# An attention layer with a ternary linear on one core: q and k projected transposed, rotated by swapping PSUM banks, and moved into 64-row groups by DMA

## The chip, the cores and the metric

One core of one Trainium2 chip. The metric is device time in microseconds of one execution; a kernel's time is the median of its runs. TensorE, VectorE, ScalarE, GpSimd and SyncE (SP) each run their own queue in program order and wait on semaphores; matmuls write to PSUM banks of 512 float32 columns.

## The reference

For each of 8 batches of 256 tokens and 256 channels, with 16 heads of 16 channels:

```
h = layernorm(x);  q, k, v = split(h @ w_qkv + b_qkv)            # per head: 16 + 16 + 16
q = q*cos + rotate_half(q)*sin;  k = k*cos + rotate_half(k)*sin   # tables by token, 8 frequencies
score = softmax(where(causal, q k^T / 4, -9e15))
x = x + (score v) @ w_o + b_o
x = x + layernorm(x) @ ternary(w_f)^T + b_f
```

Everything is float32 in and out.

## The kernel before

A batch passes through steps that four sequences of a *turn* share: z (normalise, project q, k and v, rotate), a (bring q and k into the form for scores, score them, take the maxima), b (scores transposed, exponentials, causal mask, values) and c (attention output, residual, second norm, ternary linear). `turn(z, a, b, c)` lists each engine's steps by hand; three turns stand before a hardware loop of three passes with two turns each, two turns behind it. The loop makes z of a ninth, empty batch too.

Accuracy comes from splitting float32 into a high float32r part and the rest (low). `qk_project` (L846 for the bias, L825 for six matmuls of 512 columns, for each half `t` of the tokens) puts tokens on partitions and q and k in columns. VectorE multiplies by the tables (`rope_products`, L655 and L660), GpSimd and VectorE add (`rope_sum`, L320), ScalarE writes high parts twice (`high_parts`, L490, L492) and VectorE and GpSimd the low ones (`low_parts`, L326, L328), which gives each head 64 columns: q as high, low, high and k as high, high, low, then strip masks and ones. `qk_transpose` (L876) turns these on TensorE, 32 transposes a batch in eight steps, and `qkt_copy` (L499 on ScalarE seven times, L681 on VectorE once) takes them out of PSUM into `q_t` and `k_t`, where each head has 64 partitions.

`scores(a, m)` has six steps. Each starts when the maxima of the step before are taken, adds a triangular mask to two banks (L892) and multiplies (L898); `maxima` (L689) then reduces both banks. The maxima of a batch are split, transposed by TensorE, copied out by ScalarE and put by two DMAs (L355, 16 KB each) into two rows of `q_t`, so that `scores_t` (L925) yields scores less their maximum, keys on partitions. ScalarE takes exponentials (`exps`, L508), GpSimd masks (`causal`, L409), TensorE forms the values and the row sums (`values`, L948), ScalarE copies them (`o_copy`), TensorE transposes (`o_transpose`, L958), VectorE divides (`normalise_attention`, L705, L707). Then four transposes (`attn_transpose`, L791), a float32 projection of eight matmuls (`attn_project`, L967), the residual and statistics on VectorE, deviation on GpSimd (`deviation2`), the second normalisation (L561), four transposes, the ternary linear (L967) and the output. Matmuls of zeros keep TensorE busy at the start and in the last turns (`busy_start`, `busy_end`).

Of the kernel before, what the change touches and what calls it, by code (L numbers as in the profile page):

```python
# [41 lines left out]
P = 128  # L42
# [10 lines left out]
VW = 32  # L53
FILLS = 3 * G
BIAS_LOW = 32
# [4 lines left out]
BELOW = PROD + 2  # L60
STRIP_MASK = -2.0 ** 53
MEMSETS = 16

TAB_COS, TAB_SIN = 0, HD
TAB = HD + 2 * HD
C_TAB, C_ID, C_MASK, C_END = 0, T * TAB, T * TAB + P, T * TAB + 2 * P

def do(seq, step, *args):

    if seq:
        step(seq, *args)

def first(seq):

    return seq if seq and isinstance(seq.pair, int) and seq.c == 0 else None

def final(seq):  # L80

    return seq if seq and isinstance(seq.pair, int) and seq.c == B - 1 else None

class Seq:

    def __init__(self, c, pair=0):
        self.c, self.pair, self.slot = c, pair, c % 2

    def number(self):
        return self.pair * 2 + self.c

    def count(self, per, n):

        least = per * self.c + n
        if isinstance(self.pair, int):
            return least
        assert least > 0
        return self.pair * (2 * per) + least  # L100

    def slot_count(self, per, n):

        least = per * (self.c // 2) + n
        if isinstance(self.pair, int):
            return least
        assert least > 0
        return self.pair * per + least

def wait(eng, sem, value):

    if not isinstance(value, int) or value > 0:
        eng.wait_ge(sem, value)

def wait_apart(eng, sem, value, passed):

    wait(eng, sem, value)  # L120
    if not isinstance(value, int):
        eng.sem_inc(passed, 1)
# [10 lines left out]
def layer_kernel(nc, x, w_qkv, b_qkv, w_o, b_o, w_f, b_f, consts, out):  # L133
    ctx = ExitStack()
    with ctx:
# [8 lines left out]
        tab = const[:, C_TAB:C_ID].rearrange("p (t n) -> p t n", t=T)  # L144
        ident = const[:, C_ID:C_MASK]
        ident_bf = sb("ident_bf", [P, P], BF16)
        ident_r = sb("ident_r", [P, P], F32R)
        swap_bf = sb("swap_bf", [P, P], BF16)
        tri_bf = sb("tri_bf", [P, 4, STRIP], BF16)
        wqkv = sb("wqkv", [P, C, 3 * D])  # L150
# [13 lines left out]
        bias = sb("bias", [BIAS_LOW + 1, 3 * D])  # L164
        bias_h = sb("bias_h", [BIAS_LOW + 1, QK], F32R)
        bias_rows = sb("bias_rows", [BIAS_LOW + 1, QK], F32R)
        linear_bias = sb("linear_bias", [P, 2, D])
        qkv_bias = sb("qkv_bias", [P, 3 * D])
        ones_r = sb("ones_r", [BIAS_LOW + 1, P], F32R)

        xs = sb("xs", [P, B + 1, T, D])
# [7 lines left out]
        rope_c = sb("rope_c", [P, T, QK])  # L179
        rope_s = sb("rope_s", [P, T, QK])  # L180
        roped = sb("roped", [P, T, H, 2, HD])
        q_parts = sb("q_parts", [P, T, H, ROWS], F32R)
        k_parts = sb("k_parts", [P, T, H, ROWS], F32R)
        q_t = [sb(f"q_t{i}", [P, PAIRS, S], F32R) for i in range(2)]
        k_t = [sb(f"k_t{i}", [P, PAIRS, S], F32R) for i in range(2)]
        v = [sb(f"v{i}", [P, T, H, VW]) for i in range(2)]
        neg_max = sb("neg_max", [P, T, 2, PAIRS])
        max_parts = sb("max_parts", [P, T, 2, 2, PAIRS], F32R)
        max_t = sb("max_t", [2 * H, S])

        probs = [sb(f"probs{i}", [P, FILLS // 2, 512]) for i in range(2)]
        o_t = [sb(f"o_t{i}", [P, 2, 512]) for i in range(2)]
# [25 lines left out]
        consts_in, w_in = sem("consts_in"), sem("w_in")  # L218
        wqkv_in = [sem(f"wqkv_in{c}") for c in range(C)]
        bias_in, v_bias_in, linear_bias_in = sem("bias_in"), sem("v_bias_in"), sem("linear_bias_in")  # L220
        x_in = [sem(f"x_in{i}") for i in range(3)]
        memsets = sem("memsets")
        zeros_made = sem("zeros_made")
        dve_passed, pool_passed = sem("dve_passed"), sem("pool_passed")
# [3 lines left out]
        bias_h_made, bias_made = sem("bias_h_made"), sem("bias_made")  # L228
# [10 lines left out]
        rope_made = [sem(f"rope_made{t}") for t in range(T)]  # L239
        high_made = sem("high_made")  # L240
        low_made = [sem(f"low_made{t}") for t in range(T)]
        v_made = sem("v_made")
        qkt_ps = sem("qkt_ps")
        qkt_act, qkt_dve = sem("qkt_act"), sem("qkt_dve")
# [4 lines left out]
        max_rows = [sem(f"max_rows{i}") for i in range(2)]  # L249
# [17 lines left out]
        LOOPS = (B - 2) // 2  # L267

        def turns(eng, turn):

            turn(Seq(0), None, None, None)
            turn(Seq(1), Seq(0), None, None)
            turn(Seq(2), Seq(1), Seq(0), None)
            with eng.Fori(0, LOOPS) as pair:
                for u in range(2):
                    turn(Seq(3 + u, pair), Seq(2 + u, pair), Seq(1 + u, pair), Seq(u, pair))
            turn(None, None, Seq(B - 1), Seq(B - 2))
            turn(None, None, None, Seq(B - 1))
# [17 lines left out]
        qkt_banks = [a0_ps, a1_ps, *score_ps]  # L296
        QKT_ACT = (0, 1, 2, 3, 4, 6, 7)
        QKT_DVE = (5,)

        ot_banks = [c_ps, pv_ps]  # L300

        def wait_qkt_evacuated(eng, s, n):

            copied, mine = (qkt_act, QKT_ACT) if n in QKT_ACT else (qkt_dve, QKT_DVE)
            wait(eng, copied, s.count(len(mine), mine.index(n) + 1))

        def wait_qkt_of_last(eng, s, n):

            copied, mine = (qkt_act, QKT_ACT) if n in QKT_ACT else (qkt_dve, QKT_DVE)
            wait(eng, copied, s.count(len(mine), mine.index(n) + 1 - len(mine)))  # L310

        def rope_sum(a, eng, t):

            wait(eng, rope_mul, a.count(2, t + 1))
            wait(eng, low_made[t], a.count(1, 0))
            for half in range(2):
                dst = roped[:, t, :, :, half * HALF:(half + 1) * HALF].rearrange("p h w i -> p (h w) i")
                cos = rope_c[:, t, half * D:(half + 1) * D].rearrange("p (n i) -> p n i", i=HALF)
                sin = rope_s[:, t, half * D:(half + 1) * D].rearrange("p (n i) -> p n i", i=HALF)
                last = eng.tensor_tensor(dst, cos, sin, ALU.add)  # L320
            last.then_inc(rope_made[t], 1)

        def low_parts(a, eng, t):

            wait(eng, high_made, a.count(2, t + 1))
            eng.tensor_tensor(q_parts[:, t, :, HD:2 * HD], roped[:, t, :, 0, :],  # L326
                              q_parts[:, t, :, 0:HD].bitcast(F32), ALU.subtract)
            eng.tensor_tensor(k_parts[:, t, :, 2 * HD:PROD], roped[:, t, :, 1, :],  # L328
                              k_parts[:, t, :, 0:HD].bitcast(F32), ALU.subtract).then_inc(low_made[t], 1)
# [4 lines left out]
        def _(sp):  # L334
# [7 lines left out]
            for i, b in enumerate((b_o, b_f)):  # L342
                sp.dma_start(linear_bias[:, i, :],
                             b.rearrange("(a n) -> a n", a=1).to_broadcast([P, D])).then_inc(linear_bias_in, 16)
# [19 lines left out]
            def turn(z, a, b, c):  # L364
                do(b, move_maxima)
                do(c, store)
# [715 lines left out]
```

## Time and profile before

| | |
|---|---|
| runs, median of 3 | 258.67 us (257.92 to 263.96) |
| the profiled execution | 259.46 us, its span 257.6 us |
| busy: TensorE, VectorE, ScalarE, GpSimd | 217.2, 179.2, 125.3, 110.8 us |
| mean granted clock of TensorE | 0.973 |

Spans go from the first to the last instruction. Busy times count an engine's own instructions, so an engine can be busy and off the path, or idle and on it.

### The profile page before, as it was taken

The numbers are of one execution on the slowest core, as the hardware profiler recorded it, in microseconds if no ns is written. First come the engines' busy times: TensorE is split into PE (matmuls) and PEld (weight loads), VectorE is DVE, ScalarE is ACT, GpSimd is POOL, SyncE is SP. The second block draws the span as 40 slices with busy tenths as digits, with TensorE's granted clock in tenths as the row PEclk, the third lists the DMA queues.
The fourth block names the chain that finished last, engine by engine and source line by source line (L and its number), as shares of the span: only waits on it lengthen the run. The fifth ranks groups of instructions, "written<-read, shape, count | busy, mean of one in ns | idle before, by whom it ended". The sixth has DMA issues, their size and how long they took to land.

```text
span 257.6 us, 5946 instructions
## 1 busy us (share of the span) xinstructions
PE 217.2 (84%) x2061; PEld 160.9 (62%) x2064; DVE 179.2 (70%) x399; ACT 125.3 (49%) x244; POOL 110.8 (43%) x201
## 2 busy tenths in 40 slices
PE   0485885995989998999899989998999898869864
PEld 0243753863776687678766967796779675546533
DVE  1848588699968796888778777868786877311151
ACT  3503611747373936485648555755656561354100
POOL 2604122168118903881386148515841691093030
PEclk9999799999999999999999999999999999986997
DMA  6950000000000010001000000100010001000101
GB/s 220 280 176 0 0 3 1 5 3 3 3 5 3 4 41 8 0 0 43 3 0 31 14 0 0 41 5 0 0 41 5 0 0 45 5 3 0 41 0 41
DMA packets 6105, 6.88 MB, mean 27 GB/s; under 512 B 427, under 2 KB 5675, under 8 KB 6092
## 3 DMA queue, kind: packets, MB, share of 16 engines
q1 hardware_dynamic: 5804, 5.92, 7.3%
q10 hardware_dynamic: 288, 0.79, 0.8%
q8 instruction: 8, 0.13, 0.2%
q14 instruction: 5, 0.04, 0.1%
HBM read 4.34 MB, written 2.10 MB: 25 GB/s over the span
## 4 chain that ended last, share of the span: by engine, by line
PE 47%; DVE 32%; issue 10%; ACT 4%; POOL 3%; DMA 2%; DVEq 1%; POOLq 0%; ACTq 0%
DVE neg_max L689 13%; PE c_ps L967 13%; PE a_ps L825 8%; PE score_ps L898 4%; PE scoret_ps L925 4%; PE pv_ps L948 4%; PE score_ps L892 3%; DVE xn L561 3%; PE a_ps L876 3%; PE c_ps L791 3%; POOL rstd L401 2%; DVE x L734 2%; DVE stats L567 2%; ACT probs L508 2%; DMA xs<-in_L_attn_x 2%
## 5 line engine op out<-in xcount | busy, mean ns | idle before, releaser
L508 ACT ACTIVATE probs<-scoret_ps 128x512 f32<-128x512 f32 x96 | 52.5, 603 | 40.7 <-PE scoret_ps L925 40.5
L689 DVE TENSOR_REDUCE neg_max<-score_ps 128x2 f32<-128x512 f32 (+1 forms) x96 | 61.4, 680 | 6.3 <-PE score_ps L898 6.2
L409 POOL TENSOR_SCALAR_AFFINE_SELECT probs<-probs 128x256 f32<-128x256 f32 (+1 forms) x96 | 48.1, 520 | 14.8 <-ACT probs L508 14.0
L399 POOL TENSOR_SCALAR rstd<-mean_var 128x2 f32<-128x2 f32 x17 | 3.3, 192 | 102.9 <-DVE mean_var L570 102.9
L925 PE MATMUL scoret_ps<-q_t,k_t 64*128 64x256 f32 (+1 forms) x256 | 26.4, 306 | 6.7 <-ACT probs L508 6.6
L948 PE MATMUL pv_ps<-probs,v 128*32 128x128 f32 (+1 forms) x512 | 26.7, 339 | 0.0
L925 PEld LDWEIGHTS scoret_ps<-q_t,k_t 64*128 64x128 f32 x256 | 18.5, 192 | 12.8 <-ACT probs L508 9.2
L898 PE MATMUL score_ps<-k_t,q_t 64*128 64x128 f32 (+1 forms) x256 | 25.6, 299 | 0.0
L892 PE MATMUL score_ps<-tri_bf,ident_bf 64*128 64x128 bf16 (+1 forms) x96 | 15.4, 239 | 9.6 <-DVE neg_max L689 8.1
L499 ACT CAST q_t<-a_ps 128x512 fp32r<-128x512 f32 x16 | 9.4, 588 | 26.2 <-PE a_ps L876 26.2
L892 PEld LDWEIGHTS score_ps<-tri_bf,ident_bf 64*128 64x128 bf16 x96 | 5.5, 94 | 23.0 <-DVE neg_max L689 17.7
L948 PEld LDWEIGHTS pv_ps<-probs,v 128*32 128x32 f32 x512 | 14.1, 111 | 8.7 <-issue 0.8
L320 POOL TENSOR_TENSOR roped<-rope_c,rope_s 128x256 f32<-128x256 f32 x18 | 12.8, 732 | 15.5 <-DVE rope_s L660 15.5
L747 DVE TENSOR_TENSOR xs<-c_ps,x_bias 128x512 f32 (+1 forms) x8 | 5.5, 692 | 19.6 <-PE c_ps L967 19.6
L967 PE MATMUL c_ps<-wf_t,xn_t 128*128 128x256 f32 x64 | 18.5, 440 | 0.0
L655 DVE TENSOR_TENSOR rope_c<-a_ps,const 128x512 f32<-128x512 f32 x18 | 12.3, 685 | 8.9 <-PE a_ps L825 8.9
L898 PEld LDWEIGHTS score_ps<-k_t,q_t 64*128 64x128 f32 x256 | 18.0, 188 | 0.2
L490 ACT CAST q_parts<-roped 128x512 fp32r<-128x512 f32 x16 | 10.1, 631 | 16.5 <-POOL roped L320 14.1
L825 PE MATMUL a_ps<-wqk_h,xn_h 128*128 128x512 f32 x36 | 16.6, 462 | 0.0
L561 DVE TENSOR_SCALAR xn<-xs,mean_var,rstd 128x256 f32 (+1 forms) x18 | 9.0, 540 | 10.6 <-POOL rstd L401 10.6
L526 ACT COPY o_t<-pv_ps 128x512 f32<-128x512 f32 x16 | 9.5, 591 | 12.9 <-PE pv_ps L948 12.9
L967 PEld LDWEIGHTS c_ps<-wf_t,xn_t 128*128 128x128 f32 x64 | 13.6, 221 | 3.5 <-ACT xn_t L521 0.3
(114 smaller groups left out, 491.9 us busy)
## 6 DMA issues: line engine op xcount, KB each, us to landing
xs<-in_L_attn_x SPq DMA_DIRECT2D x8, 256.0 KB, 7.8
out_y<-xs SPq DMA_DIRECT2D x8, 256.0 KB, 2.2
wqkv<-in_L_attn_w_qkv ACTq DMA_DIRECT2D x2, 384.0 KB, 4.8
qkv_bias<-in_L_attn_b_qkv SPq DMA_DIRECT2D x1, 384.0 KB, 6.8
wo<-in_L_attn_w_o SPq DMA_DIRECT2D x1, 256.0 KB, 6.8
wf<-in_L_ffn_weight SPq DMA_DIRECT2D x1, 256.0 KB, 7.3
q_t<-max_t SPq DMA_DIRECT2D x16, 16.0 KB
const<-in_consts SPq DMA_DIRECT2D x1, 176.0 KB, 4.9
```

The lines of the kernel that those rows point to most:

```text
L320: last = eng.tensor_tensor(dst, cos, sin, ALU.add)
L409: nc.gpsimd.affine_select(out=blk, in_=blk, compare_op=ALU.is_ge, fill=0.0, base=0, pattern=[[0, blk.shape[1]], [1, P]], channel_multiplie ...
L508: nc.scalar.activation(probs[n // 6][:, n % 6, :], scoret_ps[n % 2][:], ACT.Exp).then_inc(exp_done, 1)
L561: last = nc.vector.tensor_scalar(dst[:, t], src[t], mv[:, t, 0:1], rs[:, 1, t:t + 1], ALU.subtract, ALU.mult)
L655: nc.vector.tensor_tensor(rope_c[:, t].rearrange("p (n i) -> p n i", i=HD), src[:].rearrange("p (n i) -> p n i", i=HD), spread(tab[:, t, T ...
L689: nc.vector.tensor_reduce(neg_max[:, t, r, pairs.start:pairs.stop], score_ps[r][:].rearrange("p (h k) -> p h k", k=keys), AX.X, ALU.max, n ...
L825: last = mm(dst, xpart[:, c, toks], wpart[:, c, :], start=start, stop=c == C - 1 and xpart is xn_l)
L892: mm(diagonal, (ident_bf if i == r else swap_bf)[rows, :], tri_bf[rows, 0:len(pairs), :], start=i == 0, stop=False, skip_group_check=True)
L898: last = mm(dst[:, i * keys:(i + 1) * keys], q_t[a.slot][rows, u, t * P:(t + 1) * P], k_t[a.slot][rows, u, 0:keys], start=False, stop=u == ...
L925: last = mm(dst[:, i * width:(i + 1) * width], k_t[b.slot][rows, u, t * P:(t + 1) * P], q_t[b.slot][rows, u, t * P:S], start=True, stop=True)
L948: last = mm(pv_ps[VW * i:VW * (i + 1), base + t * P:base + S], v[b.slot][:, t, 4 * g + i, :], src, start=t == 0, stop=t == 1)
L967: last = mm(c_ps[:, cols], src_t[:, c, t * P:(t + 1) * P], w[:, c, :], start=c == 0, stop=c == C - 1)
```

## The change

The host permutes the columns of w_qkv and its bias: q and k come as four groups of 128 columns, by side of the rotation (first or second half of a head's channels) and by q or k. `qk_project` now has the weights stationary, so channels lie on partitions and tokens in columns; the first sides go to one bank and the second to another, so that a rotation takes its other half from the other bank. The bias is added in the products on VectorE. `high_parts` and `low_parts` write one tile `parts`, and twelve DMAs a batch on SP's queue, from 64 partitions to 8 each, bring the parts into `qk_rows`, of which there are three (`SLOTS`). The transposes and their copies are gone. Constant rows come by DMA once for each slot. The factor 1/4 moves into the exponential.

The turns are written out (the loop over `n` is Python's), with five sequences, the last, d, for residual, second norm and ternary linear of the batch that had its attention projected a turn before. The zero matmuls of the last turns are gone. For batches 0 and 1, z is written out ahead of the turns.

```diff
-LOOPS = (B - 2) // 2 ... with eng.Fori(0, LOOPS) as pair: ...
+SLOTS = 3
+TURNS = B + 4
         def rope_sum(z, eng, s):
+            wait(eng, rope_mul, 2 * z + 2)
+            wait(eng, low_made[s], z)
+            eng.tensor_tensor(roped[:, s], rope_c[:, s], rope_s[:, s], ALU.add if s else ALU.subtract).then_inc(rope_made[s], 1)
         def low_parts(z, eng, s):
+            wait(eng, high_made, 2 * z + s + 1)
+            eng.tensor_tensor(parts[:, s, 1:3, :], roped[:, s], parts[:, s, 0:4:3, :].bitcast(F32),
+                              ALU.subtract).then_inc(low_made[s], 1)
# SP
+            def move_rows(z, s):
+                wait(sp, high_made, 2 * z + s + 1)
+                wait(sp, scoret_done, FILLS * (z - SLOTS + 1))
+                for part, of in enumerate((slice(0, 4, 3), slice(0, 3, 2), slice(1, 4, 2))):
+                    if part == 1:
+                        wait(sp, low_made[s], z + 1)
+                    for r in range(2):
+                        at = ROWS * r + HD * part + HALF * s
+                        sp.dma_start(qk_rows[z % SLOTS][at:at + HALF].bitcast(F32),
+                                     parts[ROWS * r:ROWS * (r + 1), s, of, :].bitcast(F32)).then_inc(rows_in[z % SLOTS], 16)
+            for n in range(TURNS):
                 do(b, move_maxima)
+                do(z, move_rows, 0)
+                do(z, move_rows, 1)
+                if n == 0:
+                    late_loads()
+                do(d, store)
# GpSimd, for n in range(1, TURNS); late is z from n = 2 on
                 do(c, causal, 4)
+                do(d, deviation2)
                 do(c, causal, 5)
+                do(d, add_bias2)
                 do(b, causal, 0)
+                do(late, rope_sum, pool, 0)
                 do(b, causal, 1)
+                do(late, rope_sum, pool, 1)
+                do(late, low_parts, pool, 0)
                 do(b, causal, 2)
+                do(c, add_bias)
+                do(b, causal, 3)
+                do(valid(n + 2), deviation)
# ScalarE
+            def high_parts(z, s):
+                wait(act, rope_made[s], z + 1)
+                if z > 0:
+                    wait(act, rows_in[(z - 1) % SLOTS], slot_count(z - 1, 16 * MOVES))
+                nc.scalar.copy(parts[:, s, 0:4:3, :], roped[:, s]).then_inc(high_made, 1)
+                nc.scalar.copy(max_t[:], a1_ps[0:2 * H, 0:S]).then_inc(maxt_made, 1)     # in max_t_copy
                 do(c, exps, 4)
                 do(c, o_copy, 0)
+                do(b, max_t_copy)
                 do(c, exps, 5)
+                do(b, exps, 0)
+                do(d, xn2_t_copy)
+                do(c, o_copy, 1)
+                do(b, exps, 1)
+                do(late, high_parts, 0)
+                do(late, high_parts, 1)
+                do(b, exps, 2)
                 do(c, attn_t_copy)
+                do(b, exps, 3)
+                do(valid(n + 1), xn_high)
# VectorE
+                for w in range(2):                                                        # in rope_products(z, s)
+                    src = qk_banks[s][:, w * S:(w + 1) * S]
+                    bias = qk_bias[:, 2 * s + w:2 * s + w + 1]
+                    nc.vector.scalar_tensor_tensor(rope_c[:, s, w], src, bias, cos, ALU.add, ALU.mult)
+                    last = nc.vector.scalar_tensor_tensor(rope_s[:, 1 - s, w], src, bias, sin, ALU.add, ALU.mult)
+                do(b, split_maxima)
+                do(a, maxima, 0)
+                do(d, residual)
+                do(a, maxima, 1)
+                do(late, rope_products, 0)
+                do(d, second_normalise)
+                do(a, maxima, 2)
+                do(late, rope_products, 1)
+                do(a, maxima, 3)
+                do(late, v_copy)
+                do(late, low_parts, dve, 1)
+                do(valid(n + 1), first_normalise)
+                do(a, maxima, 4)
                 do(c, normalise_attention, 0)
                 do(c, normalise_attention, 1)
+                do(d, output)
+                do(a, maxima, 5)
+                do(valid(n + 1), xn_low)
+                do(valid(n + 2), first_statistics)
# TensorE
+            def qk_project(z, s):
+                if s == 0:
...
+                    wait(pe, v_made, z)
+                    wait(pe, maxt_made, z - 1)
+                for w in range(2):
+                    cols = slice((2 * s + w) * P, (2 * s + w + 1) * P)
+                    dst = qk_banks[s][:, w * S:(w + 1) * S]
+                    for c in range(C):
+                        for xpart, wpart in ((xn_h, wqk_h), (xn_h, wqk_l), (xn_l, wqk_h)):
+                            last = mm(dst, wpart[:, c, cols], xpart[:, c, :], ...
+                    wait(pe, rows_in[a % SLOTS], slot_count(a, 16 * MOVES))               # in scores, m == 0
+                do(c, scores_t, 4)
+                do(a, scores, 0)
+                do(c, values, 0)
+                do(c, values, 1)
+                do(b, maxima_transpose)
+                do(late, qk_project, 0)
+                do(c, scores_t, 5)
+                do(a, scores, 1)
+                do(late, qk_project, 1)
+                do(d, xn2_transpose)
+                do(b, scores_t, 0)
+                do(a, scores, 2)
                 do(c, values, 2)
                 do(c, values, 3)
+                do(late, v_project)
+                do(d, ternary_linear)
+                do(b, scores_t, 1)
+                do(a, scores, 3)
                 do(c, o_transpose)
+                do(b, scores_t, 2)
+                do(a, scores, 4)
                 do(c, attn_transpose)
+                do(b, scores_t, 3)
+                do(a, scores, 5)
                 do(c, attn_project)
+                do(valid(n + 1), xn_transpose)
```

## Rows read from the trace of the kernel before

**Rows 1.** The page's chain that ended last, shares of the span by engine

```profile
PE 47%; DVE 32%; issue 10%; ACT 4%; POOL 3%; DMA 2%; DVEq 1%; POOLq 0%; ACTq 0%
```

**Rows 2.** Windows, a steady turn and the tail: us, busy by engine (x instructions), PEclk, DMA

```profile
149.58:174.51 24.93, 23.59 (x251) 18.43 (x250) 19.97 (x46) 15.00 (x30) 12.87 (x22) 1.00 0.03 12
...
224.20:257.60 33.40, 24.90 (x163) 15.48 (x162) 7.23 (x18) 9.33 (x17) 10.94 (x19) 0.84 0.05 16
```

**Rows 3.** The chain that ended last, in order of time: start us, us, what

```profile
57.73 0.66 DVE rope_s L660 x2
...
68.23 1.41 PE a_ps L825 x12
...
153.47 1.21 DVE neg_max L689 x2
...
154.73 0.39 PE score_ps L892 x4
155.12 0.40 PE score_ps L898 x8
...
156.03 1.59 PE a_ps L825 x6
157.62 0.44 PE c_ps L791 x4
158.06 0.43 PE scoret_ps L925 x4
158.49 0.79 PE pv_ps L948 x16
...
161.17 0.29 PE score_ps L892 x4
161.46 0.29 PE score_ps L898 x4
...
162.00 1.94 PE c_ps L967 x8
...
168.78 0.26 DVE rsum L705
...
169.06 0.44 DVE attn L707
...
171.69 1.80 PE c_ps L967 x8
...
225.35 0.71 PE scoret_ps L925 x8
226.06 1.08 ACT probs L508 x2
```

**Rows 4.** Windows, that turn, PE and PEld busy: first line L876 alone, then L846

```profile
149.58:174.51 24.93, 3.38 (x33) 2.96 (x32) 1.00 0.03 12
...
149.58:174.51 24.93, 0.83 (x2) 0.37 (x2) 1.00 0.03 12
```

**Rows 5.** Groups by line and shape in that turn: busy us, mean ns | idle before

```profile
L409 POOL TENSOR_SCALAR_AFFINE_SELECT probs<-probs 128x512 f32<-128x512 f32 x4 | 2.8, 726 | 0.3 <-ACT probs L508 0.3
...
L424 POOL TENSOR_TENSOR x_bias<-x,linear_bias 128x512 f32<-128x512 f32 x1 | 1.3, 1320 | 0.0
...
L490 ACT CAST q_parts<-roped 128x512 fp32r<-128x512 f32 x2 | 1.3, 635 | 0.0
...
L561 DVE TENSOR_SCALAR xn<-xs,mean_var,rstd 128x256 f32 x2 | 0.7, 410 | 1.2 <-POOL rstd L401 1.2
```

**Rows 6.** SP's timeline (start, us); then a window: last columns DMA share, GB/s

```profile
95.65 1.30 SPq L355 DMA_DIRECT2D q_t<-max_t  x2
...
97.58:98.04 0.46, 0.46 (x4) 0.40 (x3) 0.41 (x2) 0.46 (x2) 0.01 (x1) 1.00 0.12 36
```

**Rows 7.** Windows at the start: an idle TensorE, then its granted clock (PEclk)

```profile
21.40:24.10 2.70, 0.00 (x1) 0.00 (x0) 2.67 (x6) 1.77 (x4) 1.62 (x2) 1.00 0.00 0
24.90:28.40 3.50, 3.19 (x22) 3.00 (x21) 1.95 (x7) 1.01 (x2) 0.21 (x2) 0.51 0.00 0
```

More of the change, by code:

```diff
@@ L54 @@
 FILLS = 3 * G
-BIAS_LOW = 32
+SLOTS = 3
+MOVES = 12
 EPS = 1e-5
@@ L59, with valid, do, slot_count @@
 STRIP = 64
-BELOW = PROD + 2
 STRIP_MASK = -2.0 ** 53
[L62 to L108, printed above, removed]
+BELOW = PROD
+MAXROW = PROD + S // STRIP - 1
+ROWS_IN = MAXROW + 2
+MEMSETS = 2 + SLOTS
+C_ID, C_MASK, C_COS, C_SIN, C_END = 0, P, 2 * P, 2 * P + S, 2 * P + 2 * S
+def valid(n):
+    return n if 0 <= n < B else None
+def do(b, step, *args):
+    if b is not None:
+        step(b, *args)
 def wait(eng, sem, value):
-    if not isinstance(value, int) or value > 0:
+    if value > 0:
         eng.wait_ge(sem, value)
[L117 to L122, printed above, removed]
+def slot_count(b, per, n=None):
+    return per * (b // SLOTS) + (per if n is None else n)
 def spread(ap, axis, n):
@@ L265, in layer_kernel, with batches @@
         y_out = sem("y_out")
[L267 to L278, printed above, removed]
+        TURNS = B + 4
+        def batches(n):
+            return [valid(n - i) for i in range(5)]
         def score_fill(n):
@@ L528, in turn @@
-            def turn(z, a, b, c):
+                wait(act, pv_done, G * c + 2 * octet + 2)
+                nc.scalar.copy(o_t[:, octet, :], pv_ps[:]).then_inc(o_made[octet], 1)
+            high_weights(0)
+            high_weights(1)
+            xn_high(0)
+            high_value_weights()
+            high_parts(0, 0)
+            high_parts(0, 1)
+            xn_high(1)
+            high_parts(1, 0)
+            high_parts(1, 1)
+            for n in range(1, TURNS):
+                z, a, b, c, d = batches(n)
+                late = z if n > 1 else None
@@ L817, in ternary_transpose, with xn_transpose @@
                 pe.wait_ge(wf_ready, 1)
                 transposed(c_ps, wf_up, wft_ps)
[L820 to L831 removed]
+            def xn_transpose(y):
+                wait(pe, xn_made, y + 1)
+                if y == 0:
@@ new lines, in v_project @@
+            def v_project(z):
+                wait(pe, rope_mul, 2 * z + 1)
+                if z == 0:
+                    pe.wait_ge(wvl_made, 1)
+                for t in range(T):
+                    toks = slice(t * P, (t + 1) * P)
+                    for c in range(C):
+                        for xpart, wpart in ((xn_h, wv_h), (xn_h, wv_l), (xn_l, wv_h)):
+                            last = mm(a1_ps[:, t * D:(t + 1) * D], xpart[:, c, toks], wpart[:, c, :],
+                                      start=c == 0 and xpart is xn_h and wpart is wv_h, stop=c == C - 1 and xpart is xn_l)
+                last.then_inc(v_ps, 1)
@@ new lines, in _ @@
+            qk_project(0, 1)
+            v_project(0)
+            xn_transpose(1)
+            qk_project(1, 0)
+            qk_project(1, 1)
+            v_project(1)
+            busy_start(8)
+            for n in range(1, TURNS):
+                z, a, b, c, d = batches(n)
+                late = z if n > 1 else None
+                do(c, scores_t, 4)
[10 more added lines that the diff above has]
+                do(a, scores, 2)
```

756 lines of the change are left out of this document (292 added, 464 removed).

## The prediction

> **What bounds the kernel now.** I read the page's chain first: TensorE holds 47% of it, VectorE 32%, and 10% is issue [rows 1]. Then windows, turn by turn: a steady turn takes 24.93 us, in which TensorE is busy for 23.59, VectorE 19.97, ScalarE 15.00 and GpSimd 12.87 [rows 2]. The reader should see that TensorE is within 1.3 us of having no idle time at all; nothing else is near. Third, the chain in order of time through one turn [rows 3], which gives what each step costs on the path: in the middle of a turn it is TensorE steps with two or three maxima between them. So work that leaves TensorE pays, as long as the new order keeps TensorE supplied. Whether it does is the question; I answer it by writing the new turn down, step after step.
>
> **What leaves TensorE.** The 32 transposes a batch hold 3.38 us of a turn and the two bias matmuls 0.83 [rows 4]. The projection of q and k is 24 matmuls of 256 columns instead of 12 of 512. The value projection has twelve matmuls of that shape in 1.41 us, six of 512 columns take 1.59 [rows 3]: 2.82 against 3.18, a gain of 0.4. TensorE is left with 23.59 - 3.38 - 0.83 - 0.4 = 19.0 us a turn. ScalarE loses the seven copies out of PSUM and half of the high parts (two of 512 elements for four, 0.64 each [rows 5]); it has idle time in the turn [rows 2]. VectorE loses one copy and its half of the rotation's sum; eight products of 256 elements at 0.33 each (two in 0.66 [rows 3]) replace two of 512 and four of 256. These are free or small gains. GpSimd gets both sums and one low part of 512 elements; its nearest row, an addition of that size, is 1.32 us [rows 5]. All of this would give a turn of little over 19 us, if nobody waited.
>
> **The new turn, written out.** Zero is where TensorE starts the last score step of the batch before; prices are [rows 3] if nothing else is said. TensorE, in its order: that step 0.29 + 0.29 = 0.58, the attention projection 1.80, the transposes of xn 0.44, scores_t(c,4) 0.71, scores(a,0) 0.39 + 0.40 = 0.79, two value groups 1.58: 5.90. The maxima are transposed into a1_ps and ScalarE copies them out before qk_project may write that bank: half of four transposes, 0.22, and at most half a 512-element pass, 0.32 [rows 5]: 6.44.
>
> Then 1.41 for half the projection, 0.43 for scores_t(c,5), 0.79 for scores(a,1): 9.07. TensorE's second half of the projection follows, but the next item in its queue is xn2_transpose(d), and that waits for VectorE: the maxima of step 1, 1.21, four products 1.32, the second normalisation 2 x 0.41 [rows 5]: 12.42. TensorE idles from 10.48 to 12.42, and the score, value and v_project steps are queued behind. The transposes end at 12.86.
>
> Now TensorE runs: 0.43 + 0.58 + 1.58 + 1.41 + 1.94 (ternary linear) + 0.71 for scores_t(b,1): 19.51. From there the path leaves TensorE: exponentials 1.08 (20.59), GpSimd's mask of the second half 0.73 [rows 5] (21.32), and only then the sum of side 1 on GpSimd, since causal(b,1) stands ahead of it, 1.32 (22.64), the high part on ScalarE 0.64 (23.28), the low part on VectorE, two times 0.33 (23.94). Behind that wait VectorE has queued first_normalise 0.82 (24.76), the maxima of step 4, 1.21 (25.97), and the two normalisations of the attention, 2 x (0.26 + 0.44) (27.37). TensorE's attn_transpose waits for these; it ran out of other work after scores(a,4), at about 21.7. Then 0.44 and 0.43 for scores_t(b,3), and the last score step starts at 28.24. So the loop closes at 28.2 us a turn with every engine under 70% busy: 19.0 us of TensorE work and 9 us of waits that the old order didn't have.
>
> **The row moves.** Each of the twelve is one instruction on SP's queue. The two moves of the maxima take SP 1.30 us, 0.65 each, and the packets of the second, issued at 96.30, lie between 97.58 and 98.04 [rows 6]: 1.28 us later, 8 KB into each of two partition rows in 0.46. Eight rows of 16 KB side by side at that pace take 0.92 us; on the issue alone a transfer costs 0.65. GpSimd's low part of side 0 ends at 22.64 + 1.32 = 23.96; ten of the twelve moves come behind it (four of side 0, all of side 1, and the second side can't be issued ahead of them). The last lands at 23.96 + 9 x 0.65 + 1.28 + 0.92 = 32.0 by the issue, at 23.96 + 1.28 + 10 x 0.92 = 34.4 by the transfers. The next turn's scores(a,0) wants them at 28.24 + 0.58 + 1.80 + 0.44 + 0.71 = 31.8, and everything of TensorE is queued behind that wait. So the moves cost between 0.2 and 2.6 us a turn. I take the middle: a turn of 29.6. SP's other work, the maxima's move and the store, is queued behind the twelve and still comes before anyone needs it.
>
> **The clock.** After 2.7 us without a matmul the granted clock was 0.51 for the 3.5 us from 24.90 on [rows 7], the lower level of 1.2 GHz. The new turn has two idle stretches, 1.9 and over 5 us. If the second does the same each turn, 1.7 us of TensorE work on the loop are lost. I take nothing and keep 1.7 for the range.
>
> **The sum.** Five turns lie between the last score step of batch 2 and that of batch 7. Four are full: 4 x (29.6 - 24.9) = +18.8. The fifth has no z any more, so neither projection nor products, and I put it at 23: -1.9. Before them the path loses the transposes and their copies (3.4 us and the last copy, 0.6) and gains the moves, at least 9 x 0.65 + 1.28 + 0.92 = 8.1 after the low parts; the rest of the start is the same work; I take +2, bounds -3 and +8. After the last scores, one more turn is drained (the residual and everything behind it go one turn later) and the fillers on TensorE are gone, where the tail's granted clock was 0.84 with them [rows 2]: +2, bounds -2 and +8. The span becomes 257.6 + 18.8 - 1.9 + 4 = 278.5. The profiled execution took 1.9 us more than its span and was 0.8 above the median of the runs: 279.6, say 279 for the median. Two per cent, 5 us, is about what a measurement of this kernel can tell from no change.
>
> **Rivals.**
> TensorE stays the bound (faster). If VectorE had run so far ahead that the attention is normalised when scores(a,4) ends, at 21.7, the 5.6 us wait is gone and a turn is 19.0 us plus the wait of 1.9 for xn2_transpose, some 21. Then 4 x -3.9, -5 for the fifth, +4: 241. It decides at one place: low_parts(z,1) must not wait for GpSimd, and the four VectorE steps from there to the reciprocals must fit before 21.7. For it speaks that VectorE has less than the 19.97 us of work that it has now [rows 2]; against it that scores(a,3) itself comes at 20.1, and 1.21, a v_copy, 0.66, 0.82, 1.21 and 1.40 follow it: 26 even with no wait. Chance 0.13.
>
> Within 2%. The GpSimd link comes early (the mask passes are shorter or the sum overtakes), the rows land in time, and the loop closes at 26 + 0.87 = 26.9; with a start and end at their lower bounds: 257.6 + 8 - 3 - 5, about 258. Here the removed and the added cancel. Chance 0.18.
>
> The moves set the turn (much slower). If the 36 GB/s that the two rows of [rows 6] show were a limit of a group of neighbouring rows and not of a row, a transfer to eight rows, two groups, takes 128 KB / 72 = 1.8 us; ten of them end at 43.2, 11 us late: a turn of 40 and some 330 us in all. Nothing in the trace writes more than two rows of a group at a time, so it can't be excluded. Chance 0.10.
>
> The Trainium skill has such a rule, in "SBUF — State Buffer", section "Door 1: The DMA port swizzle": four neighbouring partitions share one port of about 27 GB/s, so eight rows reach two ports. By it a transfer is 2.4 us, ten are 24 and the time would be near 370 us, by estimate. The row measured here, 36 GB/s into two rows of one such group, is above that figure and speaks against the rule as a hard limit; by the row as I use it a transfer is 0.92.
>
> **How the numbers follow.** Forecast 279 (265 to 296 by its own bounds: moves 0.2 to 2.6, clock 0 to 1.7, start and end) with a chance of 0.59; faster 0.13, cancelled 0.18, moves 0.10. The range leaves out most of the last and the lower half of the faster case: 246 to 304. Faster by over 2%: 0.13; within 0.18; slower 0.69.
>
> **What would show it.** The steady turn near 29 us, TensorE busy for about 19 of them; a wait of some 5 us ahead of the transposes of attn that ends with VectorE's normalisation; a wait of about 2 us ahead of those of xn2; VectorE waiting for ScalarE's high parts, these for GpSimd; half clock inside the turns. The step on the moves is right if the first score step of a turn waits up to 3 us for rows, wrong if it waits for none or for ten. The forecast is wrong altogether if the turn is 25 or less: then my order of VectorE's steps, or GpSimd's prices, don't hold.

## The result, and the profile after

The changed kernel takes 421.8 us (median of 4 runs, 419.3 to 429.9), the kernel before 259.5 beside it: a ratio of 1.626, 95% interval 1.610 to 1.641. The forecast was 279 us, 246 to 304. Slower was right; the size was not. The profiled execution of after took 429.9 us, and some profiled executions below are also among the longest of their kernel, so totals are compared by medians and rows only show what waits for what.

The page of after, its busy times, the DMA queue that moves the rows, and the chain by engine and by line:

```profile
PE 231.1 (54%) x1833; PEld 174.6 (41%) x1834; DVE 166.2 (39%) x364; ACT 88.2 (21%) x164; POOL 115.5 (27%) x178
...
q1 hardware_dynamic: 19424, 18.93, 30.5%
...
PE 32%; DMA 24%; SPq 17%; DVE 10%; issue 7%; POOL 5%; ACT 3%; POOLq 0%
DMA qk_rows<-parts 23%; SPq L311 11%; PE pv_ps L838 8%; PE c_ps L857 6%; PE a_ps L751 5%; PE scoret_ps L814 4%; PE score_ps L789 3%; SPq L299 3%; PE score_ps L783 2%; DVE neg_max L593 2%; PE a_ps L763 2%; DVE xn L495 2%; POOL roped L261 2%;
```

Against [rows 1], where TensorE and VectorE share the chain: now the row moves and their issue (L311) hold 34% of it, and no engine is busy for more than 54%. The chain in order of time through one turn (start, length, what) shows how:

```profile
206.54 0.61 PE score_ps L783 x4
...
211.66 2.90 PE a_ps L751 x12
...
228.91 1.24 POOL roped L261
230.15 1.23 POOL parts L266
231.38 0.02 issue
231.39 0.62 SPq L311
...
237.41 18.49 DMA qk_rows<-parts
255.90 0.05 issue
255.95 0.61 PE score_ps L783 x4
```

From one scores(a,0) to the next it is 49.4 us, in two halves that follow one another: 24.8 us of work up to GpSimd's low part of side 0, then 24.5 us in which the chain holds only SP's issues and the transfers. They can't overlap, since the projection of the next z stands behind scores(a,0) in TensorE's queue. The turn before this one as windows (length, busy times, granted clock, DMA share, GB/s), first whole, then its end:

```profile
156.00:206.50 50.50, 26.54 (x226) 20.63 (x226) 19.10 (x43) 10.61 (x20) 14.08 (x21) 0.74 0.29 40
181.20:191.30 10.10, 4.23 (x30) 3.14 (x29) 6.41 (x14) 3.27 (x6) 6.04 (x8) 0.73 0.50 62
191.30:206.50 15.20, 3.17 (x19) 2.42 (x17) 2.30 (x8) 1.67 (x3) 2.09 (x5) 0.72 0.57 81
```

And the timeline of both turns (start, length, engine, line, tiles, count, in brackets the idle time before and what ended it):

```profile
181.22 10.07 SPq L311 DMA_DIRECT2D qk_rows<-parts  x12
...
206.54 0.39 PE L783 MATMUL score_ps<-tri_bf,ident_bf 64*128 64x256 bf16 x1 [12.07 <-DMA qk_rows<-parts]
220.09 0.66 PE L707 MATMUL c_ps<-const,xn 128*128 128x128 f32 x4 [0.73 <-DVE xn L495]
235.23 1.12 PE L707 MATMUL pv_ps<-const,attn 128*128 128x128 f32 x4 [5.88 <-DVE attn L611]
255.95 0.39 PE L783 MATMUL score_ps<-tri_bf,ident_bf 64*128 64x256 bf16 x1 [13.88 <-DMA qk_rows<-parts]
...
217.73 0.48 DVE L575 SCALAR_TENSOR_TENSOR rope_c<-a_ps,qk_bias,const 128x256 f32<-128x256 f32 x1
...
230.83 1.08 DVE L266 TENSOR_TENSOR parts<-roped,parts 128x512 fp32r<-128x512 f32 x1 [1.51 <-ACT parts L434]
```

The twelve moves are issued in 10 us but land only at 206.5, some 24 us after the first started: 2.0 us each instead of the 0.92 of the forecast. (The 81 GB/s of the last window include the store of an output of 256 KB, issued at 191.3; the moves alone are 1.57 MB in 24 us, 65 GB/s.) TensorE waits 12 to 14 us for them. The 5.88 ahead of the transposes of attn is the wait the forecast had put at 5.6.

### The profile page after: what moved, and what is told of

It reads as the page before. It is cut to its first block, busy times and chain, and to the rows that moved or that the text cites. A ratio compares the mean times of both kernels' runs of the same rounds, so it can differ in the third digit from the quotient of the medians.

```text
span 428.2 us, 4735 instructions
## 1 busy us (share of the span) xinstructions
PE 231.1 (54%) x1833; PEld 174.6 (41%) x1834; DVE 166.2 (39%) x364; ACT 88.2 (21%) x164; POOL 115.5 (27%) x178
## 3 DMA queue, kind: packets, MB, share of 16 engines
q1 hardware_dynamic: 19424, 18.93, 30.5%
## 4 chain that ended last, share of the span: by engine, by line
PE 32%; DMA 24%; SPq 17%; DVE 10%; issue 7%; POOL 5%; ACT 3%; POOLq 0%
DMA qk_rows<-parts 23%; SPq L311 11%; PE pv_ps L838 8%; PE c_ps L857 6%; PE a_ps L751 5%; PE scoret_ps L814 4%; PE score_ps L789 3%; SPq L299 3%; PE score_ps L783 2%; DVE neg_max L593 2%; PE a_ps L763 2%; DVE xn L495 2%; POOL roped L261 2%; POOL probs L353 2%; POOL parts L266 1%
## 5 line engine op out<-in xcount | busy, mean ns | idle before, releaser
L789 PE MATMUL score_ps<-qk_rows 51*128 51x128 f32 (+1 forms) x256 | 36.2, 398 | 0.0
L814 PE MATMUL scoret_ps<-qk_rows 53*128 53x256 f32 (+1 forms) x256 | 31.7, 352 | 1.5 <-ACT probs L442 0.9
L751 PE MATMUL a_ps<-xn_h,wqk_h 128*128 128x256 f32 x64 | 24.8, 388 | 9.1 <-DVE xn_l L626 4.9
L789 PEld LDWEIGHTS score_ps<-qk_rows 51*128 51x128 f32 x256 | 28.0, 283 | 0.9
L814 PEld LDWEIGHTS scoret_ps<-qk_rows 53*128 53x128 f32 x256 | 21.5, 221 | 13.3 <-issue 10.1
L261 POOL TENSOR_TENSOR roped<-rope_c,rope_s 128x512 f32<-128x512 f32 x15 | 19.9, 1330 | 19.5 <-DVE rope_s L576 19.5
L857 PE MATMUL c_ps<-wo,attn_t 128*128 128x256 f32 x64 | 24.2, 544 | 0.7 <-ACT attn_t L452 0.7
L751 PE MATMUL a_ps<-xn_h,wqk_l 128*128 128x256 f32 x64 | 23.1, 361 | 0.0
L751 PE MATMUL a_ps<-xn_l,wqk_h 128*128 128x256 f32 x64 | 22.9, 357 | 0.0
L751 PEld LDWEIGHTS a_ps<-xn_h,wqk_h 128*128 128x128 f32 x64 | 17.1, 268 | 11.9 <-issue 11.3
L783 PE MATMUL score_ps<-tri_bf,swap_bf 64*128 64x128 bf16 (+1 forms) x96 | 20.4, 308 | 0.0
```

What stands on the lines that cost most here:

```text
L261: eng.tensor_tensor(roped[:, s], rope_c[:, s], rope_s[:, s], ALU.add if s else ALU.subtract).then_inc(rope_made[s], 1)
L751: last = mm(dst, wpart[:, c, cols], xpart[:, c, :], start=c == 0 and xpart is xn_h and wpart is wqk_h, stop=c == C - 1 and xpart is xn_l)
L783: mm(diagonal, (ident_bf if i == r else swap_bf)[rows, :], tri_bf[rows, 0:len(pairs), :], start=i == 0, stop=False, skip_group_check=True)
L789: last = mm(dst[:, i * keys:(i + 1) * keys], rows[:, 0, t * P:(t + 1) * P], rows[:, 1, 0:keys], start=False, stop=u == pairs[-1], skip_gro ...
L814: last = mm(dst[:, i * width:(i + 1) * width], rows[:, 1, t * P:(t + 1) * P], rows[:, 0, t * P:S], start=True, stop=True)
L857: last = mm(c_ps[:, cols], src_t[:, c, t * P:(t + 1) * P], w[:, c, :], start=c == 0, stop=c == C - 1)
```

## The experiments

Fourteen changed kernels, the last two for a question that the others left open. The kernel before was timed beside each group of them, at 257.0 to 260.0 us. "No moves" below means none after batch 2; "half clock" is TensorE's lower level, a granted clock near 0.50.

**Where the rows land (two runs).** The place of a row within its 64 is free as long as all rows of q and k agree, so only the destination changes. Step 2 puts the eight rows of a move two apart, into four groups of four neighbouring partitions instead of two; step 6 puts each into a group of its own, eight of them (seven, where rows 32 apart are counted as one). Bytes, count, queue and order stay (19424 packets and 18.93 MB on the queue in all three).

```diff
-    at = ROWS * r + HD * part + HALF * s
-    qk_rows[z % SLOTS][at:at + HALF]
+    at = ROWS * r + HD * part + s                   # step 2
+    qk_rows[z % SLOTS][at:at + HD:2]
+    at = ROWS * r + 2 * part + s                    # step 6
+    qk_rows[z % SLOTS][at:ROWS * r + PROD:6]
```

> The change as it is, but a move's eight rows stand two apart (sides interleaved) and so reach four groups of four neighbouring partitions instead of two. 
**The moves taken away (one run).** Step 6, with the moves of batches 0 to 2 alone; the scores of later batches are of the rows that lie there.

```diff
+    if n < SLOTS:
         do(z, move_rows, 0)
         do(z, move_rows, 1)
```

> Rows six apart, and only batches 0 to 2 are moved; later batches score the old rows of their slot (left out: the rows of batches 3 to 7, so the output is not the reference's). Theory G with the prediction's turn: the moves are hidden to within 0.2 to 2.6 us a turn, so this is 0 to 13 us faster than with all moves. Rival: spread rows still leave the moves on the path; then 30 us or more are saved.

Measured: step 2 332.6 us (ratio 1.304, 1.289 to 1.319), step 6 317.3 (311.3 to 317.8), no moves 316.3 (1.233, 1.221 to 1.245). Two groups 422, four 333, eight 317, no moves 316: with eight groups the twelve moves are covered, although they are as many, as large and on the same queue. Theory G has the direction, but step 2 is 33 us and step 6 27 us above its ranges: something beside the moves is slow too. The waits by what ended them (us in total, times, longest), first of after and then of the three kernels:

```profile
PE score_ps L783 <- DMA qk_rows<-parts: 96.8, 7, 18.8
```

```profile
PE score_ps L783 <- DMA qk_rows<-parts: 20.6, 7, 7.5
```

```profile
PE pv_ps L707 <- DVE attn L611: 32.7, 8, 6.0
...
PE score_ps L783 <- DMA qk_rows<-parts: 12.0, 5, 7.4
```

```profile
PE pv_ps L708 <- DVE attn L612: 32.7, 8, 6.0
...
PE score_ps L784 <- DMA qk_rows<-parts: 10.3, 2, 7.3
```

So 105 of the 162 us over before are the groups. The wait for attn stays at 32.7 us in 8 in step 6 and without moves, so part of what is left is in the order of the turn.

**The order of the turn (one run).** Step 6; GpSimd sums both sides and makes its low part before causal(b,1), ScalarE takes its high parts before exps(b,1), VectorE normalises xn2 before the products, and the attention right behind maxima 3 and its low part.

```diff
-    do(b, causal, 1)                        # GpSimd
     do(late, rope_sum, pool, 1)
     do(late, low_parts, pool, 0)
+    do(b, causal, 1)
...                                          # ScalarE: high_parts ahead of exps(b, 1)
-    do(late, rope_products, 0)              # VectorE
     do(d, second_normalise)
+    do(late, rope_products, 0)
...
     do(c, normalise_attention, 1)
     do(d, output)
+    do(a, maxima, 4)
+    do(late, v_copy)
+    do(valid(n + 1), first_normalise)
```

> Rows six apart and new orders at the places where the written-out turn puts the waits: on VectorE the second normalisation before the products, and low part, attention normalisation and output right behind the maxima of step 3; on GpSimd both sums and the low part before causal(b,1); on ScalarE the high parts before exps(b,1). Theory of the prediction (the loop closes through these queues): the waits before xn2's and attn's transposes shrink from 2 and 5.5 us to under 1 each, turn 24 to 25, time 250 to 262. Rival (TensorE's clock or its own work sets the turn): within 3% of e1_step6.

Measured: 298.6 us (1.161, 1.147 to 1.175), 19 below step 6, and outside both ranges. Its waits, and the window of the moves of one turn:

```profile
PE score_ps L783 <- DMA qk_rows<-parts: 21.4, 7, 5.1
...
PE pv_ps L707 <- DVE attn L611: 6.4, 7, 1.1
```

```profile
187.70:196.50 8.80, 6.66 (x64) 5.25 (x62) 7.67 (x15) 4.26 (x8) 6.33 (x9) 1.00 0.43 131
```

The wait for attn falls from 32.7 to 6.4 us, so it came from these three orders. Which of them made how much of it this run doesn't separate. The timeline of after does for one turn: VectorE waited 1.51 us for ScalarE's high part, the link that the forecast named (GpSimd's sum behind the mask); the other 4.4 us are VectorE's own steps behind that wait, up to the end of the normalisation. The moves come back: with the rest faster, SP's twelve issues (8.7 us) close the loop, which the next runs test.

**Moves by a second queue (three runs).** First, the four high moves from ScalarE's queue, behind each high part; the weights and constant rows are loaded before the first moves.

```diff
+    def move_high(z, s): ... move(act, z, s, 0, slice(0, 4, 3))
     do(late, high_parts, 0)
+    do(late, move_high, 0)
     do(late, high_parts, 1)
+    do(late, move_high, 1)
```

> Rows six apart and the second order of the turn (298.6 us), with four of the twelve moves (the high parts) issued by ScalarE's queue, and in the start the weights and the constant rows of the second batch loaded before, not behind, the moves of the first batch. Theory Q (with spread rows the moves are limited by SP's queue, 12 x 0.72 us, so the wait of 3.4 us a turn ahead of the first scores is SP's): eight issues behind the low parts end about 1.5 to 3 us earlier, the wait falls from 21.4 us in 7 to under 8, turns 30.5 -> 27 to 28.5, time 275 to 288. Rival B (the transfers themselves limit, at 150 to 180 GB/s): the rows land when they did, turns stay near 30, time 293 to 300.

Measured: 292.8 us (1.143, 1.134 to 1.153), 6 below, at the lower end of rival B, but not by B's reason: the turns fell to 27.6 to 28.8 us, apart from one of 31.2, about as theory Q had them, and the wait for rows from 21.4 us in 7 to 2.5 in 3. But ScalarE's issues are between its high parts and the exponentials, and TensorE waits for these:

```profile
187.00 7.90 SPq L272 DMA_DIRECT2D qk_rows<-parts  x8
...
187.16 1.46 ACTq L272 DMA_DIRECT2D qk_rows<-parts  x2
188.67 1.08 ACT L450 ACTIVATE probs<-scoret_ps 128x512 f32<-128x512 f32 x2 [1.53 <-issue]
...
189.80 0.51 PE L828 MATMUL scoret_ps<-qk_rows 53*128 53x256 f32 x4 [2.74 <-ACT probs L450]
...
193.21 3.78 PE L871 MATMUL c_ps<-wo,attn_t 128*128 128x256 f32 x8
```

Second, the four low moves of side 1 from ScalarE, behind the exponentials of step 2, and the late inputs ahead of the first moves too; third, the same behind the copy of attn_t.

```diff
     do(b, exps, 2)
+    do(late, move_low)                      # two queues
     do(c, attn_t_copy)
+    do(late, move_low)                      # copy first, in its place
```

> Rows six apart and the second order of the turn. From the third batch on the four low moves of side 1 go by ScalarE's queue behind the exponentials of step 2, the other eight by SP's; the weights, constant rows and late inputs are loaded before the first moves. Theory L (the loop of the rows sets the turn: maxima, products, sum, high and low parts, then the issues of the moves, then the first scores; TensorE's half clock follows from the waits in it): SP's last issue behind the low parts moves from 194.9 to about 191 in the turn that was 27.9 us, ScalarE no longer holds up TensorE for 2.7 us, so the turn falls to 24.5 to 26 and half clock inside the turns mostly goes; time 268 to 280 (292.8 with four high moves on ScalarE). Rival K (the clock falls whatever the waits are, for the new turn keeps TensorE only 75% busy): turns 26.5 to 28, time 283 to 292.

> The two-queue kernel with ScalarE's four moves behind its copy of attn_t instead of ahead of it. Theory C: the wait of 1.5 us ahead of the attention projection goes, with it the half clock there, and the turn falls by 2 to 4 us: 265 to 280. Rival R (the loop of the rows closes the turn whatever TensorE does: the four moves are issued 1 to 2 us later, the first scores wait for them): turns 27.5 to 29, time 285 to 294.

Measured: 291.9 us (287.7 to 297.5) for the one and 300.7 (1.164, 1.153 to 1.176) for the other. The first is outside theory L and at the upper end of rival K, whose reason the fillers below don't bear out; its turn stays at 28 to 29. The second is above both of its ranges. The chain of the first shows why, then the timeline of the second:

```profile
182.49 0.62 ACTq L273
...
183.32 1.05 ACTq L273
...
184.40 1.07 ACTq L273
...
185.50 1.44 ACTq L273
...
186.98 0.59 ACT attn_t L475
...
187.61 3.78 PE c_ps L881 x8
```

```profile
196.97 1.08 ACT L465 ACTIVATE probs<-scoret_ps 128x512 f32<-128x512 f32 x2 [4.31 <-issue]
...
198.11 1.09 PE L838 MATMUL scoret_ps<-qk_rows 53*128 53x128 f32 x8 [1.99 <-ACT probs L465]
200.26 0.39 PE L807 MATMUL score_ps<-tri_bf,ident_bf 64*128 64x256 bf16 x1 [1.06 <-DMA qk_rows<-parts]
```

ScalarE's first issue takes 0.62 us and the next three 1.05 to 1.44, and ScalarE's next step waits for them. Wherever the four stand, something of TensorE's is behind them. The twelve issues took 7.4 us on two queues (179.5 to 186.9) and 8.7 on one.

**What the moves cost by then (one run).** The two-queue kernel with the moves of batches 0 to 2 alone (later scores of the wrong batch).

> The two-queue kernel with the moves of batches 0 to 2 alone; the later batches take the rows that lie there already, so their scores are of the wrong batch. Theory L: if the moves still close the loop, the turn falls by another 1 to 3 us without them, to about 23, time 8 to 18 us below; if they no longer do, the same time within 4 us, and what is left over the kernel before is the rest of the new order.

Measured: 273.0 us (271.7 to 279.2), 19 below, about as theory L had it, with turns of 26.0 to 27.1 rather than 23. The moves still cost 2 to 3 us a turn in the faster order; and without them the new kernel is 13 us above before (260.0).

**The clock (six runs).** Zero matmuls fill TensorE's waits. First on step 6: 8 ahead of the transposes of xn2, 20 ahead of those of attn, 16 ahead of the last xn2. Then on the four-high-moves kernel, on the two-queue kernel, and there once more with 7 right ahead of the attention projection.

```diff
+    def fill_xn2(d):
+        wait(pe, x2_made, d + 1)
+        busy_start(8)                        # into c_ps
+    def fill_attn(c):
+        wait(pe, v_made, min(c + 4, B))
+        wait(pe, maxt_made, min(c + 2, B))   # then 20 into a1_ps
+    do(d, fill_xn2)
     do(d, xn2_transpose)
+    do(c, fill_attn)
     do(c, attn_transpose)
+    do(c, fill_project)                      # the last: wait y_made, busy_start(7)
     do(c, attn_project)
```

> The kernel with rows six apart (317.3 us, half clock for about 125 of its 315 us), with zero matmuls in TensorE's two waits of a turn: 8 before the transposes of xn2 (into c_ps), 20 before those of attn (into a1_ps), 16 before the last xn2. Theory C (the granted clock is a cost of its own): the waits of 2 and 5.9 us are filled, the half-clock stretches inside the turns go, and each 6.8 us of them that held TensorE work on the path gives back up to 3 us a turn: turns 31.6 -> 28 to 29, time 290 to 302. Rival W (the waits alone set the turn; TensorE at half clock only uses up time in which it would wait): the clock rises, the waits only move or the fillers lengthen them, turns stay at 31 to 33, time 313 to 325.

> e5_split with zero matmuls in TensorE's waits: 6 before the first scores of a batch (into score_ps), 6 before the transposes of xn2, 4 before those of attn, 16 before the last xn2. Theory C: beside e5_split the half-clock stretches go and the turn falls by another 1 to 3 us, time 257 to 275, beside 257 before. Rival W: within 2% of e5_split.

> The same with zero matmuls that wait for nothing new: 4 into score_ps before the first scores of a batch, 4 into c_ps before the transposes of xn2, and from the ninth turn on 16 into a1_ps before those of attn, 16 before the last xn2. Theory L: the turns stay within 0.5 us, the last turns get 2 to 4 us shorter, since TensorE's work there is on the path at half clock: 2 to 5 us below the run without fillers. Rival K: half clock goes from the turns too, 8 to 20 us below.

> The two-queue kernel (291.9 us, turns 28.2 to 29.0) with 7 zero matmuls of 512 columns into c_ps directly ahead of the attention projection, where TensorE waits 1.5 us for ScalarE's copy of attn_t, and 4 ahead of the transposes of xn2, where it waits 1.1. The projection runs at half clock there, 3.78 us on the chain. Theory C (the clock falls because of these waits, and costs 3 us a turn): the projection falls to about 1.9 us, turns to 25.5 to 27, time 270 to 284. Rival W (the clock stays down or the time goes into the next wait, for the rows): turns 28 to 30, time 288 to 300.

Measured: 316.8 (1.234, 1.225 to 1.242; without fillers 317.3), 312.1 (292.8), 298.7 (291.9) and 292.0 us (291.9). None is faster; the first and the last are in the ranges of rival W. The third, put at 2 to 20 us below by one theory or the other, is 7 above: its turns have a granted clock of 0.89, against 0.88 without fillers, and are 29.1 to 30.1 us. The second tells nothing of the clock: its fillers wait for v_copy, which this order has behind the normalisation of attn, a mistake of mine (TensorE waits 11.9 us in 5 for it). The first and the last do; the timeline of the first, then windows of three turns of the last, with the granted clock third from the end:

```profile
181.46 0.28 PE L783 MATMUL score_ps<-tri_bf,ident_bf 64*128 64x256 bf16 x1 [2.30 <-DMA qk_rows<-parts]
...
203.15 4.26 PE L882 MATMUL a_ps<-zeros_bf 128*128 128x512 bf16 x19 [0.24 <-DVE v L584]
208.78 0.66 PE L707 MATMUL pv_ps<-const,attn 128*128 128x128 f32 x4 [1.37 <-DVE attn L611]
215.28 0.28 PE L783 MATMUL score_ps<-tri_bf,ident_bf 64*128 64x256 bf16 x1 [2.04 <-DMA qk_rows<-parts]
```

```profile
107.10:137.10 30.00, 23.58 (x239) 17.78 (x240) 19.22 (x44) 10.63 (x20) 14.98 (x24) 0.97 0.23 64
137.10:167.00 29.90, 25.35 (x239) 18.49 (x243) 19.22 (x44) 10.63 (x20) 12.53 (x19) 0.91 0.22 64
196.50:224.70 28.20, 22.17 (x227) 16.52 (x221) 17.23 (x38) 10.04 (x19) 13.88 (x21) 0.99 0.23 67
```

At a granted clock of 0.91 to 0.99, where the two-queue kernel has 0.88 and turns of 28.2 to 29.0 us, the turn is no shorter: TensorE arrives earlier at the scores and waits there for rows (9.1 us in 5 over the run, 2.6 in 2 without fillers). In all of these the moves could have hidden a gain. So two more runs have fillers and no moves after batch 2 (scores of the wrong batch): step 6 with the fillers of the first, and the two-queue kernel with those of the last.

> The first order of the turn with rows six apart and the moves of batches 0 to 2 alone (316.3 us, turns of about 31.9; the later batches' scores are of the wrong rows), with the fillers of the run of 316.8 us: 8 zero matmuls ahead of the transposes of xn2, 20 ahead of those of attn, 16 ahead of the last xn2. Theory C (half clock is the 2.5 to 3.4 us by which the turn is longer than the ledger's 28.2, and the moves hid the gain): turns 28.2 to 29.5, time 290 to 304. Rival W (half clock costs nothing here either, the waits set the turn): turns 31 to 33, time 312 to 322.

> The two-queue kernel with the moves of batches 0 to 2 alone (273.0 us, turns of 26.0 to 27.1; the later batches' scores are of the wrong rows), with 7 zero matmuls ahead of the attention projection and 4 ahead of the transposes of xn2. The projection takes 3.78 us at half clock there and waits for nothing, so the seven cost 1.5 us themselves. Theory C: half clock goes from the steady turns, these fall to 24 to 25.5, time 262 to 270. Rival W: 26 to 28, time 272 to 285.

Measured: 296.0 us (1.157, 1.148 to 1.167) against 316.3 without fillers, in theory C's range, and 283.0 (1.107, 1.099 to 1.116) against 273.0, in rival W's. In the first order half clock cost 20 us, which the moves had hidden: the turns have a granted clock of 0.94 instead of 0.84. The moves were hidden behind half clock in the same way: with the fillers, they cost 21 us into eight groups too (316.8 against 296.0). Either alone can be taken away for nothing, both together give 20. In the second the fillers stand where TensorE hardly waited; they ran 3.17 us, still at half clock, and the projection behind them came out at 3.13 instead of 3.78:

```profile
183.03 3.17 PE L737 MATMUL c_ps<-zeros_bf 128*128 128x512 bf16 x7
185.99 3.13 PE L881 MATMUL c_ps<-wo,attn_t 128*128 128x256 f32 x8
```

What half clock costs in the second order stays open.

## Why the prediction was wrong

- **The row moves: the step that failed.** "Eight rows of 16 KB side by side at that pace take 0.92 us" scales the two rows of [rows 6] up by four. They wrote 36 GB/s into two rows of one group; I took that as 18 GB/s a row, when it was as well the ceiling of the group. Measured: twelve moves of 128 KB in 24 us, 65 GB/s into two groups, 33 each. From the end of GpSimd's low part to the landing the ledger (the turn as the prediction wrote it out) had 8.0 to 10.4 us; in after it took 24.5, and with the rows spread by step 6 11.0 (200.9 to 211.9). The term was 0.2 to 2.6 us a turn; in all the moves cost 105 us. The rows shown before could not decide between row and group; a rival with this mechanism had a chance of 0.10 and 1.8 us a transfer, which is near the 2.0 measured.
- **The rival's total of 330 was still 90 low.** Its turn of 40 is 20.4 us from scores(a,0) to GpSimd's low part and 19.3 to the landing; the trace has 24.8 and 24.5. And the moves slow the start as well: the first maximum of after comes at 50.8 us, 18.6 later than before, where the sum had +2. In the trace the turns grow from 41.7 us between the first maxima of batches 1 and 2 to 50.6 at the end. After 12 us without a matmul the work from scores(a,0) on runs at half clock (0.50 from 206.5 to 219.0; half the projection in 2.90 us against 1.66 in the two-queue kernel), and it is serial with the moves, since the next projection stands behind it.
- **The Trainium skill** ("SBUF — State Buffer", "Door 1: The DMA port swizzle") says that four neighbouring partitions share one port of about 27 GB/s. The trace agrees with the mechanism, in the order of two, four and eight groups, and puts the figure at 33 to 36 GB/s. By the Trainium skill rows 32 apart share a port too; no run here tells seven ports from eight. Nor do the runs show that a group is four rows: taken as groups of eight, the three placements reach one, two and six, which fits their order as well. I wrote that [rows 6] spoke against the Trainium skill's rule; the row only spoke against its figure. My estimate of 370 by that figure was 10 high: by the sum that gives the rival's 330 it is 360, an estimate too.
- **The ledger of the turn held in its main lines.** TensorE's wait for attn was put at 5.6 us: 5.88, and new orders of the three queues remove it. ScalarE's high part behind GpSimd's sum is 1.51 us of it, about what the ledger gives it (27.4 with that wait, 26 without). TensorE's work was put at 19.0 us a turn: at a clock of 0.99, 22.17 less 2.27 us of fillers, 19.9. The whole turn was put at 28.2 us without the moves; with neither moves nor most of half clock it is 30.2 to 30.7 in the middle of the run (profiled at 303.7 us, where the median is 296.0). The sums on GpSimd were put at 1.32 and took 1.33 on the mean. Small misses: a product step 0.39 us for 0.33, VectorE's low part beside GpSimd 1.08 for 0.66.
- **The clock was mis-sized.** I took nothing and kept 1.7 us a turn; without the moves it cost 20 us over the run, some 2.5 for each of eight batches. With the moves in place, filling the waits gave nothing.
- **Start and end were low.** In the step 6 kernel the first maximum comes 2.5 us later than before (34.7 against 32.2), the last batch takes 8.0 us longer from first to last maximum, the tail 6.5 (47.0 against 40.5); I had +2 for the start, +2 for the tail, and -1.9 for the turn without a z.
- **The sum.** 421.8 - 279 = 143 us, in the order in which the runs take things away: about 100 are the moves over the 5.5 in the forecast, 20 the clock (as much the moves at the pace of eight groups, since each hides the other), some 22 the start, the last turns and small prices, which no run took apart.
- **Two slips in the sums.** The forecast's own upper bound of 296 leaves the clock out; with 1.7 us for four turns it is 303, still inside the range. The rival within 2% takes off 5 us where the end's lower bound and the turn without a z make 3.9: 258.7, which changes nothing.

No version tried beats the kernel before: the fastest complete one takes 291.9 us, and with its moves after batch 2 left out 273.0.

## What to carry to other kernels

Before moving data between partitions by DMA, count the groups of neighbouring partitions (taken as four here) that one transfer writes, and price it by the group: the same bytes cost 105 us into two groups, and into eight nothing while half clock took as long, or 21 us with TensorE's waits filled. A price measured on a transfer that stays in one group must not be scaled by rows. And when a wait is removed, look for the loop that is nearly as long: here the attention, the issue of the moves and the clock each hid behind the other, so beyond the groups single repairs gave 0 to 19 us.

## What was unexpected of the hardware

Issues on a second queue got longer as the moves went on: on ScalarE 0.62 us for the first and 1.05 to 1.44 for the next three; the twelve took 7.4 us on two queues and 8.7 on one. That two queues issue at once doesn't explain it. In the two-queue kernel SP was issuing all along, the short one included; and with the copy first, ScalarE's longest issue falls behind SP's last one. SP's timelines of the two, then that issue in the chain:

```profile
179.50 7.27 SPq L273 DMA_DIRECT2D qk_rows<-parts  x8
```

```profile
192.60 0.94 SPq L335 DMA_DIRECT2D out_y<-xs  x1
```

```profile
194.22 2.00 ACTq L273
```

What the long issues wait for no run here shows. The seven zero matmuls ahead of the projection in the last run took 3.17 us, 0.45 each, all at the lower level of 1.2 GHz (granted clock 0.50 from 183.0 to 186.0), and the projection behind them still had 0.60.
